# Layer 3's first weights, loaded in the beginning of layer 2 in place of its end

**Trace summary.** How to read it: one execution, slowest core, us unless ns; L and a number is a source line. 1 busy time by engine, 2 the same in 40 slices (tenths; PEclk the granted TensorE clock), 3 DMA queues, 4 the chain that set the end, 5 groups by cost and what they waited for, 6 DMA issues and landing times. The chain is left out here.

```text
span 500.2 us, 8585 instructions; the slowest of 8 cores (488.1 to 500.2 us)
## 1 busy us (share of the span) xinstructions
PE 426.8 (85%) x2962; PEld 303.1 (61%) x2962; DVE 321.0 (64%) x804; ACT 264.6 (53%) x663; POOL 76.6 (15%) x140
## 2 busy tenths in 40 slices
PE   3899999999999799986777486966987899999994
PEld 1466757775788378985355264644763566677543
DVE  1479898999864737662957648758543757772116
ACT  2456677686656737662226657757621722215770
POOL 2114325233321103222910000000001000000000
PEclk9999999999999989998778979889897999999997
DMA  5965000000000460000288999888588580000000
GB/s 128 240 164 169 22 21 16 9 22 23 0 22 22 102 214 1 1 1 20 71 207 203 226 235 233 215 221 214 129 240 247 165 126 1 1 1 6 1 0 22
DMA packets 66904, 49.53 MB, mean 99 GB/s; under 512 B 7271, under 2 KB 62619, under 8 KB 66715
## 3 DMA queue, kind: packets, MB, share of 16 engines
q1 hardware_dynamic: 65806, 48.19, 38.0%
q10 hardware_dynamic: 864, 0.79, 0.5%
q0 software_dynamic: 192, 0.01, 0.0%
HBM read 30.81 MB, written 18.09 MB: 98 GB/s over the span
## 5 line engine op out<-in xcount | busy, mean ns | idle before, releaser
L1765 ACT ACTIVATE c_prob<-c_pS,c_low 128x128 f32<-128x128 f32 (+1 forms) x64 | 34.7, 543 | 24.6 <-DVE c_low L1669 24.4
L2263 ACT ACTIVATE d_hid<-d_pX 128x512 f32<-128x512 f32 x32 | 18.9, 598 | 44.6 <-PE d_pX L2333 44.6
L1880 PE MATMUL c_pT<-c_ident,c_prob 128*128 128x128 f32 x160 | 31.5, 299 | 3.1 <-ACT c_probT L1772 1.6
L2333 PE MATMUL d_pX<-d_xnT,wup 128*128 128x512 f32 x64 | 31.7, 608 | 1.8 <-ACT d_hid L2263 1.8
L2344 PE MATMUL d_pX<-d_wdown,d_hid 128*128 128x128 f32 x224 | 29.6, 279 | 0.0
L1021 PE MATMUL a_pG<-a_projected,a_wg 128*128 128x512 f32 x48 | 26.4, 633 | 3.5 <-DVE a_act_in L531 3.4
L1669 DVE CUSTOM_DVE_ANT_0 c_pS<-c_pS,c_rel 128x128 f32<-128x128 f32 (+1 forms) x32 | 11.6, 371 | 26.7 <-PE c_pS L1874 22.6
L2344 PEld LDWEIGHTS d_pX<-d_wdown,d_hid 128*128 128x128 f32 x224 | 27.0, 192 | 1.9 <-issue 1.0
L1898 PE MATMUL c_pT<-c_ident,c_band 128*128 128x128 f32 x64 | 11.2, 302 | 18.0 <-DMA c_band<-band_dram 17.3
L2282 ACT ACTIVATE d_probT<-d_pX 128x512 f32<-128x512 f32 (+1 forms) x48 | 20.9, 565 | 8.4 <-PE d_pX L2377 5.0
L752 ACT ACTIVATE a_prob<-a_pS,a_low 128x128 f32<-128x128 f32 (+3 forms) x32 | 16.9, 527 | 15.4 <-DVE a_low L543 15.4
(11 more groups left out here) (450 smaller groups left out, 1138.7 us busy)
## 6 DMA issues: line engine op xcount, KB each, us to landing
band_dram<-c_prob SPq DMA_DIRECT2D x32, 192.0 KB, 3.8
c_rel<-rel_dram SPq DMA_DIRECT2D x26, 192.0 KB, 4.7
rel_dram<-c_by_place SPq DMA_DIRECT2D x16, 256.0 KB, 4.2
c_band<-band_dram SPq DMA_DIRECT2D x16, 256.0 KB, 5.1
x_all<-x SPq DMA_DIRECT2D x8, 256.0 KB, 5.5
rel_dram<-a_beside SPq DMA_DIRECT2D x8, 256.0 KB, 3.8
ln_rows<-a_ln SPq DMA_DIRECT2D x8, 256.0 KB, 2.3
wup<-L_upT SPq DMA_DIRECT2D x8, 256.0 KB, 4.9
```

Of the source, the lines that this page charges most:

```text
L1765: act.activation(prob[:, h % 3, at_prob(n):at_prob(n) + k_of(n)], pS[:, n % SB, 0:k_of(n)], ACT.Exp, bias=low[:, n:n + 1], scale=-1.0, acc ...
L1880: last = pe.transpose(pT[:, bank_of["item", n], u * P:(u + 1) * P], prob[:, n // NT % 3, at_prob(n) + u * P:at_prob(n) + (u + 1) * P], ide ...
L2333: pe.matmul(up_bank(n), wup[:, e, c * P:(c + 1) * P], xnT[:, :], start=True, stop=True).then_inc(up_ready.sem, 1)
```

**Old kernel.**

| | before |
|---|---|
| time, median of 3 runs | 503.44 us (499.34 to 503.53) |
| time of the profiled execution | 501.96 us |
| span of the profiled core (core 5) | 500.2 us |
| spans of all cores | 488.1 to 500.2 us |
| TensorE busy | 426.8 us, 85% of the span |
| VectorE busy | 321.0 us, 64% |
| ScalarE busy | 264.6 us, 53% |
| read from and written to HBM | 30.81 MB, 18.09 MB |
| layer 2 | from 234.95 us to 375.58 us |

**Computes.**

```python
for layer in (0, 1, 2, 3):
    xn = _layernorm(x)
    s = attn[layer](xn)              # layer 2: 16 heads of 8, causal, with a place table
    g = _silu(ffn[layer](xn))        # layer 3: 8 experts, the best 2 of each token
    x = x + s * g

# layer 2's attention: place terms by the distance of two tokens
rel = jnp.tril(idx[:, None] - idx[None, :])
att = einsum('bhtd,bhsd->bhts', q, k) * scale + einsum('bhtd,tsd->bhts', q, embk[rel])
att = softmax(where(causal, att, -inf))
y = (einsum('bhts,bhsd->bhtd', att, v) + einsum('bhts,tsd->bhtd', att, embv[rel])) @ w_proj

# layer 3's experts
probs = softmax(x @ router_w + router_b)
for e in range(8):
    output += comb[:, e:e + 1] * (gelu(x @ expert_up[e].T) @ expert_down[e].T)
```

**Change tried.** The loop over the 13 transfers moves from behind the last head's transfers to behind the layer's own weights, ahead of the place copies and of all that the heads send and read. Layer 3's waits for them stay as they are.

```diff
@@ -1501,6 +1501,8 @@
                     sp.dma_start(dst, src).then_inc(places_loaded, 16)
                 for dst, src in weights:
                     sp.dma_start(dst, src).then_inc(loaded, 16)
+                for dst, src in weights3:
+                    sp.dma_start(dst, src).then_inc(kept.layer3_read, 16)
                 sp.wait_ge(pool_set, 4)
                 sp.wait_ge(*made_places.at(2))
                 for h in range(LEAD):
@@ -1569,9 +1571,6 @@
                         load_terms(sp, ks, k_dram, turn // 2 + 2, terms_read[turn // 2 + 2])
                     if 0 <= turn - 2 < HN:
                         read_band(turn - 2)
-                for dst, src in weights3:
-                    sp.dma_start(dst, src).then_inc(kept.layer3_read, 16)
-
             @block.gpsimd
             def _(pool):
                 pool.memset(half[:, :], -0.5).then_inc(pool_set, 1)
```

**Outcome.** The kernel now needs 1.2% more time.

With the 2.3 MB moved to layer 2's beginning the kernel takes 508.94 us (median of 4 runs, 506.84 to 509.27) against 503.49 us of the kernel before on the same chip: the ratio is 1.0119, 95% interval 1.0081 to 1.0158, so 4 to 8 us slower.

The account below looks back on a forecast made before the run. The prediction took layer 2's first 30 us and last 15 us to matter, with TensorE's order at the start set by the gated block. Minus 0.8 plus 0.8 gave no change, 503.4 us, range 499.5 to 507.5.

Parts of the forecast that it names:

- The copies' landing: Layer 2's beginning: queue drained by about 251 us, place copies landed near 252 us, place product 2.5 us late.
- the cost of 0 to 1.5 us: Layer 2's beginning: terms and distances 1.5 to 2 us late, against an estimated 2 us of slack before first scores.
- terms and distances: Inputs of layer 2's first heads: 1.5 to 2 us late, against an estimated 2 us of slack.
- The gain at the end: Layer 2's last 15 us: 0.5 to 1 us gained, from less company for the last band and layer 3's tables.
- The other side: Queue drains slower among small copies, 4 us plus 1 to 2 pass to every head: 509 us; slower by over 1%, 0.14.

**Why the prediction was wrong.**

The main cause of the 4 to 8 us: 2.3 MB given to the DMA engines ahead of small transfers that other engines wait for. The first of these are three copies of a place table, 12 KB in all, for the place product, a group of matmuls that TensorE runs early in layer 2. On the slowest core TensorE stood 5.32 us for them. In the mean of eight cores the product started 4.4 us later, the gated block, behind it in TensorE's program order, 4.2 us, the first head 3.4 us and layer 3 4.3 us. With the same thirteen issues and few bytes the loss was gone (503.28 us, ratio 0.9989).

- *The copies' landing.* The prediction had the queue drained near 251 us, the copies landed near 252 and the product 2.5 us late. The copies were issued until 251.07 us, the DMA engines were full until 255, and the product started at 255.57 us, 5.5 us later after layer 2's start than before on that core, 4.4 us in the mean. The rate of 265 GB/s wasn't the fault by much (235 GB/s from 241 to 249 us, 289 from 249 to 255). The copies went out 5.6 us later than before where I had counted 4: I had put the thirteen issues at 6.5 us though the same ones took 7.5 us at layer 2's end, and they took 7.7 us (the eight of wup, the experts' weights, 4.54 us, against 3.69 with few bytes). And the weights weren't alone: of the 1.7 MB moved from 249 to 255 us at most 0.9 MB can have been left of them and of what stood ahead of them (an estimate, from 2.8 MB in all less 8 us at 235 GB/s); behind them came the parts of q and k, which layer 2 also sends through DRAM.
- *The step that failed: the cost of 0 to 1.5 us.* It came from terms and distances (what the first heads read back from DRAM) 1.5 to 2 us late, against an estimated 2 us of slack before the first scores; the late product itself was charged with nothing in TensorE's own order. In the mean of eight cores the terms of k and the first distances were read 4.2 and 4.3 us late, the product was 4.4 us late, and 3.4 us of that were left at the first scores. The slack that there was lay in TensorE's order, and it was spent at once. Before the change TensorE idled 3.42 us for VectorE's xq, the gated block's input:

```profile
252.12 1.16 PE L1828 MATMUL c_pA<-c_place_wide,c_qf 128*128 128x128 f32 x8
256.70 1.12 PE L1846 MATMUL c_pT<-c_ident,c_xq 128*128 128x128 f32 x4 [3.42 <-DVEq L1635]
```

  After it, xq was made at 256.88 us, but its transposes had to follow two place products and started at 262.01. From the first product's start to the second's end took 3.7 us before (249.57 to 253.28) and 6.6 us after (255.57 to 262.22), since TensorE, idle from 250.25 us on, had fallen from a granted clock of 1.00 (2.4 GHz) to 0.50 (1.2 GHz):

```profile
250.00:252.00 2.00, 0.25 (x2) 0.06 (x1) 1.93 (x4) 0.00 (x0) 2.00 (x5) 1.00 0.93 223
252.00:254.00 2.00, 0.00 (x0) 0.00 (x0) 1.91 (x4) 0.00 (x0) 0.26 (x1) 0.62 1.06 323
254.00:256.00 2.00, 0.43 (x2) 0.46 (x3) 1.92 (x3) 0.00 (x0) 0.00 (x0) 0.50 1.05 283
256.00:264.00 8.00, 8.00 (x33) 6.88 (x33) 1.29 (x6) 2.33 (x7) 0.00 (x0) 0.50 0.42 115
```

  So on that core 5.5 us of lateness, less 3.4 of idle time, plus 2.9 at half clock, came to about 5 at the gated block (4.9 by the timeline). Of these, 0.7 us came back before the first scores, 4.2 us late: the kernel before had fallen to the same clock in its 3.42 us of idle time, and its third product and the first matmuls of its gated block ran at it:

```profile
256.00:262.00 6.00, 5.30 (x17) 4.30 (x18) 1.03 (x5) 1.35 (x4) 0.00 (x0) 0.50 0.82 174
257.61 1.92 PE L1828 MATMUL c_pA<-c_place_wide,c_qf 128*128 128x128 f32 x8
```

  The kernel before with only its copies issued late confirms the path: product 3.6 us later, gated block 3.2 us later, terms of k 3.4 us later, 506.23 us, ratio 1.0072.
- *What follows the copies.* The terms and distances were to be hidden. They aren't: with the weights behind the copies, so that product and gated block start as before, q's parts were sent 5.1 us later and the terms of k read 4.0 us later in the mean, and the kernel still took 507.03 us, ratio 1.0105; with the weights behind the inputs of the first two heads, 507.05 us, ratio 1.0062, where one head's distances were the first to be late. Every head has two round trips through DRAM; in the profiled execution of that last kernel, the longest of ten, a delay of 3.8 us at the third head was 6.5 us at the last.
- *The gain at the end* was put at 0.5 to 1 us. Layer 3 took 0.6 us less in the mean of eight cores, within the spread of the cores, and its first rotation still waits for its own tables, so no gain is shown. Nor does the empty end cost anything that shows: with wup in one transfer at the beginning, and the end as empty, the ratio was 1.0017.
- *The other side* was named with 509 us, a queue that drains slower, with the delay passed on to every head. The time (508.94 us) and the delay passed on (3.4 us at the first head, 4.6 at the last) are what happened, at too low a chance; the queue did not drain much slower than was reckoned.

Of the queue itself, the Trainium skill's page "DMA: Bandwidth & Descriptors", section "Queues, rings and completion order", has each DMA engine take one row's descriptors in ring order and change between rows that have work; its section "Issuing engines are not separate DMA queues" has transfers of all issuers interleave on the same 16 engines. The traces agree with the second: on cores 0 to 3 the product started at 17.2 us with the copies on ScalarE's queue and at 17.9 us with the copies on SyncE's queue behind wup in one transfer, both issued about 11 us after layer 2's start; it started at 14.7 us with no weights beside them. What the first is worth here is small: a queue of their own brought the product under 1 us, and why 12 KB still took over 6 us in it no run shows.

What stays open: how the 4 to 8 us divide. The late copies alone gave 1.3 to 5.9 us, the weights behind the copies 3.2 to 7.4 us, and the two don't add, because both make the terms late: the first since SyncE sends the place scores, made from the product, ahead of reading the terms, the second since q's parts leave late. In one execution of each, the ratio rises with the time at which the terms of k are read: 22.9 us after layer 2's start with few bytes (0.9989), 25.7 with wup in one transfer (1.0017; 25.3 on four cores with the copies from ScalarE, 1.0031), 26.6 with the copies late alone (1.0072), 27.2 with the weights behind the copies (1.0105), 27.5 with the change (1.0119). With the weights behind the first heads' inputs the terms are in time (23.0) and later distances late. That the terms are the main path is argued from this; no run makes them alone late.

**What to carry to other kernels.**

A prefetch put ahead of small transfers is paid by whatever waits for those, with its drain time beside its issue time; "there is room early" has to be read from the next waits behind it in the queue, and the end of a stage, where the last transfers have been issued, can be the place where it is free. When an engine runs in program order, follow the late input to the next things behind it on that engine, transfers that it issues included, and count TensorE's matmuls at the clock which it has after the wait. If a large prefetch has to go ahead, one transfer in place of eight, or the small copies issued by another engine, took most of the loss away here (ratios 1.0017 and 1.0031 against 1.0119): both let the copies be issued about 4 us sooner.

**What the runs showed of the hardware.**

Issuing is not a constant: one issue of SyncE took 0.43 us with little ahead of it and up to 1.62 us behind the eight transfers of wup. Three copies of 4 KB, which with few bytes ahead of them were there within 2 us of their last issue (250.37 to 252.31 us), needed over 6 us beside 2.3 MB, even from ScalarE's queue (245.84 to 251.99). And 5.3 us of waiting cost TensorE more than the wait: behind it eight place matmuls took 2.04 us at a granted clock of 0.50 (1.2 GHz) where they had taken 1.16 us at 1.00 (2.4 GHz). The kernel before paid the same a little later, behind 3.42 us of waiting: its third group of eight took 1.92 us at 0.50.
